# The self attention's probabilities multiplied on VectorE head by head, and two low halves moved to GpSimd

**Trace summary.** How to read it: one execution, slowest core, us unless ns; L and a number is a source line. 1 busy time by engine, 2 the same in 40 slices (tenths; PEclk the granted TensorE clock), 3 DMA queues, 4 the chain that set the end, 5 groups by cost and what they waited for, 6 DMA issues and landing times.

```text
span 264.3 us, 3889 instructions; the slowest of 8 cores (256.6 to 264.3 us)
## 1 busy us (share of the span) xinstructions
PE 230.1 (87%) x1276; PEld 190.9 (72%) x1276; DVE 173.8 (66%) x404; ACT 148.6 (56%) x364; POOL 113.3 (43%) x92
## 2 busy tenths in 40 slices
PE   1568998899689899999699999799996877999995
PEld 0333786798488699998487977799995656777784
DVE  2732769756736776756587899796786426585562
ACT  2416775246433676782416689486895735666821
POOL 5110032701440476782361699866684500505410
PEclk9999888888755888888888888888997999999999
DMA  4999834200770502000200392252403069960000
GB/s 105 300 352 343 293 87 162 79 0 2 238 236 14 229 1 76 7 0 0 79 2 0 125 312 104 64 177 63 175 2 119 1 223 270 337 244 1 2 0 20
DMA packets 8995, 32.03 MB, mean 121 GB/s; under 512 B 2320, under 2 KB 2832, under 8 KB 8976
## 3 DMA queue, kind: packets, MB, share of 16 engines
q1 hardware_dynamic: 8976, 31.79, 36.2%
HBM read 31.66 MB, written 0.13 MB: 120 GB/s over the span
## 4 chain that ended last, share of the span: by engine, by line
PE 55%; DVE 19%; POOL 10%; issue 7%; ACT 7%; DMA 1%; SPq 0%; DVEq 0%; ACTq 0%; POOLq 0%
PE banks L627 31%; PE banks L684 4%; DVE w_raw_r L1000 4%; PE banks L632 3%; POOL work L388 3%; PE banks L631 3%; ACT w_hi L415 2%; PE banks L890 2%; PE banks L701 2%; POOL work L380 2%; POOL w_raw_r L338 2%; PE banks L709 2%; PE banks L807 2%; PE banks L635 2%; POOL work L363 2%
## 5 line engine op out<-in xcount | busy, mean ns | idle before, releaser
L338 POOL TENSOR_TENSOR w_raw_r<-w_raw,w_hi 128x512 fp32r<-128x512 f32 (+4 forms) x30 | 46.0, 1536 | 23.8 <-ACT w_hi L415 23.8
L404 ACT ACTIVATE work_r<-banks 128x512 fp32r<-128x512 f32 x51 | 30.3, 601 | 30.3 <-PE banks L890 12.6
L415 ACT ACTIVATE w_hi<-w_raw 128x768 fp32r<-128x768 f32 (+4 forms) x49 | 45.9, 941 | 0.0
L1000 DVE TENSOR_TENSOR w_raw_r<-w_raw,w_hi 128x768 fp32r<-128x768 f32 (+2 forms) x27 | 32.6, 1220 | 2.3 <-ACT w_hi L415 2.1
L469 ACT ACTIVATE silu_out<-banks 128x256 f32<-128x256 f32 (+1 forms) x33 | 12.5, 381 | 33.5 <-PE banks L627 21.7
L627 PE MATMUL banks<-work_r 128*128 128x256 f32 (+1 forms) x144 | 30.4, 352 | 0.2 <-DVE work_r L1305 0.2
L331 POOL TENSOR_TENSOR st<-st,neg_half 128x1 f32<-128x1 f32 (+1 forms) x14 | 7.9, 567 | 52.2 <-DVE st L965 52.2
L627 PEld LDWEIGHTS banks<-work_r 128*128 128x128 f32 x144 | 24.7, 210 | 2.5 <-issue 0.6
L1099 DVE SCALAR_TENSOR_TENSOR hidden<-silu_out,wexp,banks 128x128 f32<-128x128 f32 x48 | 14.5, 344 | 16.9 <-ACT silu_out L469 16.7
L631 PE MATMUL banks<-work_r 128*128 128x128 f32 (+1 forms) x80 | 25.5, 344 | 0.0
L632 PE MATMUL banks<-work_r 128*128 128x128 f32 (+1 forms) x80 | 22.5, 306 | 0.0
(11 more groups left out here) (210 smaller groups left out, 635.4 us busy)
## 6 DMA issues: line engine op xcount, KB each, us to landing
w_raw<-in_weights SPq DMA_DIRECT2D x18, 768.0 KB, 8.1
w_raw<-in_weights SPq DMA_DIRECT2D x20, 512.0 KB, 5.6
work<-in_weights SPq DMA_DIRECT2D x6, 768.0 KB, 13.6
w_raw<-in_weights SPq DMA_DIRECT2D x2, 384.0 KB, 14.3
tables<-in_tables SPq DMA_DIRECT2D x1, 576.0 KB, 12.8
on_all<-in_on_all SPq DMA_DIRECT2D x1, 404.0 KB, 9.1
x<-in_x SPq DMA_DIRECT2D x1, 256.0 KB, 4.1
work<-in_ctx SPq DMA_DIRECT2D x1, 128.0 KB, 2.2
```

The costliest lines, as they stand in the source:

```text
L338: ins = pool.tensor_tensor(part(j, 1)[:, c], raw_chunk(j)[:, c], f32(part(j, 0))[:, c], ALU.subtract)
L404: act.activation(dst, src, ACT.Copy, scale=scale).then_inc(done, 1)
L415: ins = act.activation(part(j, 0)[:, c], raw_chunk(j)[:, c], ACT.Copy)
L1000: ins = dve.tensor_tensor(part(j, 1)[:, c], raw_chunk(j)[:, c], f32(part(j, 0))[:, c], ALU.subtract)
```

**Old kernel.**

| what | value |
|---|---|
| time, median of 3 runs | 266.67 us (266.47 to 266.77) |
| profiled execution: its own time beside its span | span 264.3 us on the slowest core; the runs' times are those of the line above |
| spans of the 8 cores | 256.6 to 264.3 us |
| mean granted clock of core 7, the slowest | 0.863 |
| PE, DVE, ACT, POOL busy | 87%, 66%, 56%, 43% |
| chain that ended last | PE 55%, DVE 19%, POOL 10%, issue 7%, ACT 7% |

**Reference program.**

```python
h = _rmsnorm(x, ln1_w)
q, k, v = h @ Wq, h @ Wk, h @ Wv           # 32, 4 and 4 heads of 128
q, k = _rope(q, pos), _rope(k, pos)
scores = einsum('bqhd,bkhd->bhqk', q, k) / sqrt(HD)
scores = where(causal, scores, -1e9)
attn = softmax(scores, axis=-1)            # exp(s - max) * (1 / sum)
o = einsum('bhqk,bkhd->bqhd', attn, v).reshape(B, S, NH * HD) @ Wo
```

**Patch.** VectorE multiplies each head's probabilities by its reciprocal sum, two `tensor_scalar` of 128x256 per pair in place of GpSimd's one `tensor_tensor` of 128x512, for all 16 pairs. They stand in VectorE's list behind the maximum of the slot's scores. The low halves of the chunks `q5` and `q7` go from VectorE to GpSimd, in two parts each.

```diff
 LO_POOL = [CHUNK[k] for k in (
-    "xkv", "xq", "xo", "k", "v", "q0", "q1", "q2", "q3", "q4", "o0", "q6", "o2", "o4", "o6", "shared", "moe1_1", "moe1_5",
+    "xkv", "xq", "xo", "k", "v", "q0", "q1", "q2", "q3", "q4", "q5", "o0", "q6", "q7", "o2", "o4", "o6", "shared", "moe1_1", "moe1_5",
     "moe1_10", "moe1_14")]
...
             for slot in S_SLOTS:
-                for p in pairs_at(slot, 2):
-                    pool.wait_ge(s["rc"], p + 1)
-                    pool.tensor_tensor(prob[p % 4], prob[p % 4],
-                                       rec[:, p % 4, :].rearrange("p (e o) -> p e o", o=1).to_broadcast([P, 2, S]),
-                                       ALU.mult).then_inc(s["pn"], 1)
                 split_lo(S_SPLITS.get(slot - 2), (1,))
...
                 for p in pairs_at(slot, 2):
                     dve.wait_ge(s["ex"], 2 * (p + 1))
-                    if p >= 4:
-                        dve.wait_ge(s["pn"], p - 3)
                     dve.reciprocal(rec[:, p % 4, :], sums[:, p % 4, :]).then_inc(s["rc"], 1)
...
                                       negate=True).then_inc(s["nm"], 1)
+                for p in pairs_at(slot, 2):
+                    dve.wait_ge(s["rc"], p + 1)
+                    for e in range(2):
+                        ins = dve.tensor_scalar(prob[p % 4][:, e, :], prob[p % 4][:, e, :], rec[:, p % 4, e:e + 1], None,
+                                                ALU.mult)
+                    ins.then_inc(s["pn"], 1)
                 q = quad_at(slot, PV_AT + 1)
```

**After the run.** Run time went up by 1.8%.

The change made the kernel slower: 272.4 us median (270.62 to 272.83, 4 runs) against 266.57 us, ratio 1.018 (95% interval 1.014 to 1.023). The profiled execution took 270.62 us; its spans are 261.6 to 268.8 us, where the kernel before had 256.6 to 264.3 us. The forecast was 265.7 us.

What follows compares the result with a forecast made beforehand. The prediction took GpSimd to be on the chain from 147 to 167 us and TensorE to be without gaps from 167 to 195 us. It summed 266.67 - 1.3 + 0.3 = 265.7 us, range 263.8 to 267.8 us.

Steps and rivals of the forecast that it cites:

- GpSimd's multiplications were on the chain from 147 to 167 us: Self attention, 147 to 167 us: GpSimd's sums, low halves and multiplications follow each other on the chain; 1.3 us won.
- VectorE gets 32 operations of 353 ns: Multiplications moved to VectorE: each like the 128x256 row of 353 ns, about 0.6 us a pair, some 10 us in all.
- the transposes that started at 166.61 us come 1.3 us sooner: Up to 166.61 us: VectorE runs about 1.8 us later, its multiplication ends near 165.3 us, GpSimd's ended at 166.56; 1.3 us won.
- VectorE has 2 us of 9 free behind 167 us: Behind the transposes: VectorE has about 2 us of 9 free and needs 1.2 us more, so TensorE stays without gaps.
- the end of the self attention loses 0.3 us: Near 198 to 202 us: full VectorE pushes a low half and the last reciprocals back by up to 0.7 us; 0.3 us lost.
- two chunks less on VectorE save 2.9 us: VectorE loses two chunks: q5 of 1.2 us, and one of 1.68 us beside GpSimd.
- The way to the slower side: VectorE, full from 150 to 170 us, becomes TensorE's wait, tail loses 0.7 us more; about 268 us; slower had chance 0.30.

**Why the prediction was wrong.**

The main cause: the multiplications on VectorE take 17.7 us, not 10 us. A `tensor_scalar` of 128x256 float32 takes 346 ns with GpSimd idle, but one that starts while GpSimd executes a `tensor_tensor` may have to wait for it: ten of the 32 ended 0.15 us after GpSimd's instruction and took 0.70 to 1.38 us. A pair is 0.60 us alone, 16 pairs 9.6 us; the other 8.1 us are waits. The stage of the self attention, from VectorE's first maximum of scores to its last reciprocals, took 58.6 us on core 7 before, with VectorE busy for 49.4 us of it. After the change it took 63.9 us with VectorE busy for 61.0 us, and VectorE sets its length. What follows the attention's output stayed at 50.6 us. The kernel went from 266.57 to 272.4 us.

- That GpSimd's multiplications were on the chain from 147 to 167 us, and that freeing GpSimd is worth a little over 1 us: right in kind. With VectorE's multiplications cut to one column the kernel took 260.06 us (ratio 0.984), and the stage was 2.1 us shorter than before on cores of like clock. That was with the two low halves moved as well.
- That VectorE gets 32 operations of 353 ns, 0.6 us a pair, some 10 us in all: this is the step that failed. The row was of an instruction with no GpSimd instruction beside it. The first five pairs of core 0 took 1.64, 0.61, 1.64, 1.32 and 1.98 us, 7.2 us and not 3.0. The warning was on view: the forecast itself called a low half of VectorE 1.68 us long "beside GpSimd", against 1.23 us for one alone, and this was counted as a saving and not carried over to the new instructions. The normalisations of rows, 0.47 us each also beside a running GpSimd, looked like a counterexample; they are in the form with an accumulator.
- That the transposes that started at 166.61 us come 1.3 us sooner: counted from the first maximum they came at 24.7 us before (core 7) and 26.3 us after (core 0), 1.5 us later. Their multiplication, forecast to end near 165.3 us, ended at 166.61 us on core 0, although the stage began 1.5 us sooner on this core.
- That VectorE has 2 us of 9 free behind 167 us, needs 1.2 us more, and TensorE stays without gaps: failed for the same reason. The stretches of 9, 9 and 10 us that TensorE had filled show 8.20, 8.75 and 8.60 us, with VectorE busy 9.0 of 9 and 10.0 of 10 us in the last two.
- That the end of the self attention loses 0.3 us: behind the last reciprocals nothing was lost. From there to the addition of the attention's output the kernel took 13.2 us before and 13.1 us after where the clock granted in 205 to 215 us was 1.00 and the mean clock 0.86 to 0.88, and 14.0 and 13.8 to 13.9 us where it was 0.83. What pushed the last reciprocals back was the stage in front of them.
- That two chunks less on VectorE save 2.9 us (1.2 and 1.68 us): on core 7 about 1.8 us, 8.5 us for six before and 6.7 us for four after, since one of the four that stay grew from 1.23 to 2.35 us beside GpSimd. On the four cores where it did not grow they took 5.6 us, 2.9 us less. Moving them was the good part of the change: with the multiplications alone moved the kernel took 273.91 us (1.033).
- The way to the slower side was named, VectorE becoming what TensorE waits for, and it is what happened, but it was sized at 268 us, again with unstretched instructions.

What tells waits from work: with most of GpSimd's low halves cut to one column, VectorE's instructions unchanged, the multiplications took 11.1 us and the kernel 267.55 us (ratio 1.006, interval 0.998 to 1.014). At a clock of 0.90 and more the stage was 56.0 us before, 62.8 us with the change, 57.0 us with GpSimd's low halves cut and 53.9 us with VectorE's multiplications cut to one column. Cutting GpSimd's low halves also makes them ready sooner, but a comparison of the change's own cores does not have this flaw: one low half of VectorE took 2.35 us beside GpSimd on four cores and 1.21 us on the other four, and at like clock the stage was 63.9 us on the former and 62.8 us on the latter, longer by just that wait. In a form of the multiplications that adds an accumulator, which never waits (462 to 479 ns in all 32), the stage was 2.1 and 2.6 us shorter than the change's in two comparisons, although each instruction is 0.14 us dearer from start to start. So the waits are the larger part of the loss. They aren't all: with few of them left the stage was still 3.1 us longer than with one column, so the mere work of some 10 us took back what the relief of GpSimd had won. That the accumulator form saves time in the whole kernel is not shown: 270.55 us and, later, 270.3 us beside 271.17 us of the change. The first time it lost the 2.1 us again behind the stage. Cores granted 0.66 to 0.74 in 205 to 215 us took 15.4 to 15.6 us from the last reciprocals to the addition, two granted 0.83 and 1.00 took 14.5 and 14.4 us, and the change's 13.1 to 13.9 us; so about 1 us goes with the lower clock, and what the rest is owed to stays open.

The Trainium skill, "SBUF — State Buffer", section "Who interferes with whom", names both halves of this: `tensor_scalar` can take the port pair shared with GpSimd for a whole instruction, the form that writes out its accumulator does not. By that rule the new instructions had to be costed with waits; the traces agree with it, 1381 ns at the most against 479 ns.

**What to carry to other kernels.**

Cost an instruction that moves to VectorE by a row that has the same form and the same neighbour: look whether GpSimd was running beside that row, and if the instruction will run beside GpSimd, add the waits: here 0.5 us a pair in the mean, beside instructions of GpSimd of 1.28 us. Look at the longest instruction of a group and not at its mean, since a wait for GpSimd counts as busy time. Taking operations of 1.04 us off a busy engine wins little when the engine that gets them has 0.9 us idle in the same 20 us, as VectorE had here in 147 to 167 us; and when a stage no longer gets shorter with TensorE's clock, TensorE isn't what to work on.

**What the runs showed of the hardware.**

- A `tensor_scalar` of 128x256 float32 in SBUF took 333 to 355 ns with GpSimd idle and up to 1381 ns (core 0) beside GpSimd's `tensor_tensor`; each that waited ended 0.15 us after GpSimd's instruction. With an accumulator output it took 462 to 479 ns on core 7 whatever GpSimd did.
- Alone, the next VectorE instruction started 0.26 us after the plain form and 0.40 us after the accumulator form: the accumulator output cost 0.14 us an instruction, and the waits that it took away were 0.25 us an instruction on average (8.1 us by 32).
- VectorE's `tensor_tensor` with two SBUF inputs waits in the same way: 128x1024 took 1.21 to 1.23 us alone and up to 2.35 us in the change.
- What a stage wins can be lost behind it while the clock is lower. In 205 to 215 us the six cores of low mean clock were granted 0.66 to 0.74 with the accumulator form, 0.83 or 1.00 with the change and before (three cores of 0.83 with the change, two before). At 0.83 the kernels before and after took 0.7 to 0.8 us longer on these cores from the last reciprocals to the addition than at 1.00.
